# Flamingo block: softmax denominators applied after the weighted values, with row sums from extra columns, 64-row scores, and a new order of work

### Which function is being tuned?

```python
q = split_heads(layernorm(x) @ W_q + b_q)        # 8 x 256 x 256 -> 16 heads of 16
k, v = split_heads(ctx @ W_k + b_k), split_heads(ctx @ W_v + b_v)   # 77 rows
scores = einsum('bhqd,bhkd->bhqk', q, k) / sqrt(16)
probs = softmax(scores, axis=-1)
out = einsum('bhqk,bhkd->bhqd', probs, v)
x = x + tanh(gate) * (concat_heads(out) @ W_o + b_o)
```

### What was edited?

The probabilities stay undivided. The block-diagonal values get eight more columns, which select the heads, so that a product gives the weighted values and the eight sums of each query together; for that the product is turned round, with the transposed probabilities stationary and 136 columns of values and selectors moving (two tiles of queries by five tiles of keys and heads, for each group of heads). VectorE takes the reciprocals of the sums and multiplies while it copies the result out of PSUM; TensorE transposes that result in four tiles for the output projection. The eight heads of a unit are split into two halves of four: the scores are two products of 64 rows (partitions 0 to 63 and 64 to 127) and 308 columns in place of products of 128 rows and 512 and 104 columns, and the blocked keys are half as wide. Queries and the context tile have two buffers, the output projection runs two batches late, and all five engines have a new order. VectorE's step is now: units 0 to 3 in order (maximum, subtraction), the first division behind unit 0, statistics for the batch after next, the residual of the batch before last and its statistics behind unit 1, then both normalisations and the second division behind unit 3. The second layer norm's constants are folded (one GpSimd operation of the pair takes another form).

```diff
+HG = HT // 2
+KC = KV * HG
+VW = P + HT
...
-        v_blk = sb("v_blk", [P, KT * PT, P])
+        v_blk = sb("v_blk", [P, KT * PT, VW])
...
-        q_t = sb("q_t", [P, KT, S])
+        q_t = sb("q_t", [P, 2, KT, S])
...
-        kb = sb("kb", [P, 2, KT, SC])
+        kb = sb("kb", [P, 2, KT, KC])
...
-        def by_row(p):
-            return p[:, 0:SC].rearrange("p (n h) -> p n h", h=HT)
+        def by_half(p):
+            return p[:, 0:SC].rearrange("p (n g h) -> p g n h", g=2, h=HG)
+        def score_halves(i):
+            return score[i][:].rearrange("p (g c) -> p g c", g=2)[:, :, 0:KC]
...
-            def scores(g, b, u, first):
+            def scores(g, par, u, first):
                 dt, qt = divmod(u, 2)
                 if not (first and u < 2):
                     pe.wait_ge(sub_done, 4 * g + u - 1)
-                for c in range(0, SC, 512):
-                    w = min(512, SC - c)
-                    last = nc.tensor.matmul(score[u % 2][:, c:c + w], q_t[:, dt, qt * P:(qt + 1) * P],
-                                            kb[:, b % 2, dt, c:c + w], start=True, stop=True)
+                for hg in range(2):
+                    rows = slice(hg * HG * HD, (hg + 1) * HG * HD)
+                    last = nc.tensor.matmul(score[u % 2][:, hg * 512:hg * 512 + KC], q_t[rows, par, dt, qt * P:(qt + 1) * P],
+                                            kb[rows, par, dt, :], start=True, stop=True)
                 last.then_inc(s_psum, 1)
             def prob_transposes(g, u):
-                pe.wait_ge(norm_done, 4 * g + u + 1)
+                pe.wait_ge(exp_done, 4 * g + u + 1)
                 if not (isinstance(g, int) and g == 0 and u == 0):
                     pe.wait_ge(pt_ready, 8 * g + 2 * u)
                 for grp, tiles in enumerate(((0, 1, 2), (3, 4))):
...
                 pe.wait_ge(pt_ready, 8 * g + 4 * dt + 4)
                 pe.wait_ge(v_in[dt], 16 * HT * (g + 1))
-                for j in range(PT):
-                    last = nc.tensor.matmul(bank[1][:, dt * S:(dt + 1) * S], v_blk[:, dt * PT + j, :],
-                                            prob_t[:, dt * PT + j, :], start=j == 0, stop=j == PT - 1)
+                for qt in range(HALVES):
+                    for j in range(PT):
+                        last = nc.tensor.matmul(bank[1][:, qt * VW:(qt + 1) * VW], prob_t[:, dt * PT + j, qt * P:(qt + 1) * P],
+                                                v_blk[:, dt * PT + j, :], start=j == 0, stop=j == PT - 1)
                 last.then_inc(pv_psum, 1)
-            def project_out(g):
+            def out_transposes(g):
+                pe.wait_ge(oq_ready, KT * g + KT)
+                transpose4(bank[0], o_q).then_inc(ot_psum, 1)
...
+            def attention_step(layer, b, n, par):
                 g = b + B * layer
                 start = layer == 0 and n == 0
-                settled = n is None or n >= 2
-                pe.wait_ge(qt_ready, KT * g + 1)
+                some = n != 0
+                two = n is None or n >= 2
+                three = n is None or n >= 3
+                final_step = n == B - 1
+                pe.wait_ge(qt_ready, KT * g + KT)
                 pe.wait_ge(kb_ready, g + 1)
-                scores(g, b, 0, start)
-                pe.wait_ge(qt_ready, KT * g + KT)
-                pe.wait_ge(v_ready, g + 1)
-                if n != 0:
+                scores(g, par, 0, start)
+                if some:
+                    prob_transposes(g - 1, 2)
+                if two:
+                    if three:
+                        pe.wait_ge(stage_ready, staged(layer, g - 3))
+                    out_transposes(g - 2)
+                if layer == 1 and three:
+                    route_logits(g - 3, bank[1][:, HALVES * VW:])
+                if some:
+                    if n == 1:
+                        pe.wait_ge(v_ready, g + 1)
                     weighted_values(g - 1, 0)
-                    prob_transposes(g - 1, 2)
-                scores(g, b, 1, start)
-                if n != 0:
+                scores(g, par, 1, start)
+                if some:
                     prob_transposes(g - 1, 3)
+                if some:
+                    pe.wait_ge(oq_ready, KT * g - 1)
                 else:
-                    values(g + 1)
-                if settled:
+                    pe.wait_ge(v_ready, g + 1)
+                if layer == 1 and three:
+                    pe.wait_ge(logit_done, b - 2)
+                if not final_step:
+                    values(g + 1, 1 - par)
+                if two:
+                    pe.wait_ge(ot_ready, g - 1)
+                if not final_step:
+                    norm_t(g + 1)
+                if two:
+                    if not final_step:
+                        pe.wait_ge(v_ready, g + 2)
+                    project_out(g - 2, bank[1])
+                scores(g, par, 2, start)
+                prob_transposes(g, 0)
+                if not final_step:
+                    queries(g + 1)
+                else:
+                    pe.wait_ge(x_new, g - 1)
+                    weighted_values(g - 1, 1)
+                scores(g, par, 3, start)
+                prob_transposes(g, 1)
+                if some and not final_step:
+                    if two:
+                        pe.wait_ge(x_new, g - 1)
+                    else:
+                        pe.wait_ge(v_ready, g + 2)
+                    weighted_values(g - 1, 1)
+                if final_step:
+                    out_transposes(g - 1)
+                    pe.wait_ge(ot_ready, g)
+                if two:
+                    if not final_step:
+                        pe.wait_ge(qt_ready, KT * g + 2 * KT)
                     norm2_t(g - 2)
-                scores(g, b, 2, start)
-                if n != 0:
-                    weighted_values(g - 1, 1)
-                prob_transposes(g, 0)
-                if layer == 1 and settled:
-                    route_logits(g - 2, b - 2)
-                scores(g, b, 3, start)
-                if n != 0:
-                    project_out(g - 1)
-                if n != B - 1:
-                    if settled:
-                        pe.wait_ge(stage_ready, staged(layer, g - 2))
-                        if layer == 1:
-                            pe.wait_ge(logit_done, b - 1)
-                    norm_t(g + 1)
-                prob_transposes(g, 1)
-                if n != B - 1:
-                    queries(g + 1)
-                    if n != 0:
-                        pe.wait_ge(x_new, g)
-                        values(g + 1)
...
-                nc.vector.tensor_reduce(mx[:, u], of_heads(score[u % 2]), AX_X, ALU.max).then_inc(max_done, 1)
+                of = mx[:, u].rearrange("p (g h) -> p g h", g=2)
+                nc.vector.tensor_reduce(of, score_halves(u % 2).rearrange("p g (n h) -> p g h n", h=HG), AX_X, ALU.max).then_inc(max_done, 1)
                 dve.wait_ge(max_done, 4 * g + u + 1)
                 if not start:
                     dve.wait_ge(pt_psum, 8 * g - 8 + 2 * u + 2)
-                nc.vector.tensor_tensor(by_row(prob[u]), by_row(score[u % 2]), mx[:, u].unsqueeze(1).to_broadcast([P, KV, HT]),
-                                        ALU.subtract).then_inc(sub_done, 1)
-            def sums(g, u):
-                dve.wait_ge(exp_done, 4 * g + u + 1)
-                nc.vector.tensor_reduce(total[:, u], of_heads(prob[u]), AX_X, ALU.add).then_inc(sum_done, 1)
-                dve.wait_ge(sum_done, 4 * g + u + 1)
-                nc.vector.reciprocal(recip[:, u], total[:, u]).then_inc(recip_done, 1)
-            def add_attention(layer, b, g):
+                nc.vector.tensor_tensor(by_half(prob[u]), score_halves(u % 2).rearrange("p g (n h) -> p g n h", h=HG),
+                                        of.unsqueeze(2).to_broadcast([P, 2, KV, HG]), ALU.subtract).then_inc(sub_done, 1)
+            def normalise_out(g, dt):
+                dve.wait_ge(pv_psum, KT * g + dt + 1)
+                pv = bank[1][:, 0:HALVES * VW].rearrange("p (q c) -> p q c", q=HALVES)
+                nc.vector.reciprocal(recip[:], pv[:, :, P:]).then_inc(recip_done, 1)
+                dve.wait_ge(recip_done, KT * g + dt + 1)
+                nc.vector.tensor_tensor(o_q[:, :, dt * P:(dt + 1) * P].rearrange("p q (h d) -> p q h d", d=HD),
+                                        pv[:, :, 0:P].rearrange("p q (h d) -> p q h d", d=HD),
+                                        recip[:].unsqueeze(3).to_broadcast([P, HALVES, HT, HD]), ALU.mult).then_inc(oq_ready, 1)
...
-                nc.vector.memset(v_blk[:], 0.0).then_inc(v_zero, 1)
+                nc.vector.tensor_copy(v_blk[:, :, P:], head_sel[:].unsqueeze(1).to_broadcast([P, KT * PT, HT]))
+                nc.vector.memset(v_blk[:, :, 0:P], 0.0).then_inc(v_zero, 1)
...
-                        kb[:, b % 2, dt, :].rearrange("p (n h) -> p n h", h=HT),
```

(153 more changed lines are left out.)

261 lines of the change are left out of this document (140 added, 121 removed).

### Where does the old version spend its time?

The page is one execution under the profiler, slowest core; times in us unless marked ns, Lnnn a source line. Parts: engine busy times, 40 slices in busy tenths (PEclk is TensorE's granted clock), DMA queues, the critical chain, the costliest instruction groups (busy, mean ns, idle before and its releaser), DMA issues.

```text
span 978.2 us, 17477 instructions
## 1 busy us (share of the span) xinstructions
PE 888.4 (91%) x5476; PEld 796.0 (81%) x5476; DVE 634.8 (65%) x1221; ACT 429.9 (44%) x940; POOL 391.4 (40%) x381
## 2 busy tenths in 40 slices
PE   5888888899977888888899998999999999999996
PEld 3666666799975676666688898999999999999985
DVE  3899998455556999997754545373646464555556
ACT  2444545377753444445223435262626253534430
POOL 5666765477765766663567100202020101010100
PEclk9999999899999999999999999999999999999998
DMA  5423223266650000001211205141413231323152
GB/s 200 162 66 125 65 65 128 87 206 216 198 158 14 12 10 11 10 13 48 86 55 64 82 23 147 61 122 43 117 50 113 68 112 67 102 75 107 56 172 86
DMA packets 78547, 88.10 MB, mean 90 GB/s; under 512 B 35288, under 2 KB 50550, under 8 KB 78384
## 3 DMA queue, kind: packets, MB, share of 16 engines
q1 hardware_dynamic: 74960, 81.13, 26.7%
q0 software_dynamic: 3552, 6.55, 1.9%
HBM read 65.34 MB, written 23.63 MB: 91 GB/s over the span
## 4 chain that ended last, share of the span: by engine, by line
PE 63%; DVE 23%; issue 5%; ACT 3%; DMA 3%; POOL 1%; SPq 1%; DVEq 0%; POOLq 0%; ACTq 0%
PE score L253 11%; PE score L254 11%; PE score L255 11%; PE bank_p L253 7%; PE bank_p L254 6%; PE bank_p L255 6%; DVE total L1164 5%; DVE mx L1155 4%; DVE xn L1119 3%; DVE prob L1159 2%; DMA raw<-w_second_d 2%; PE bank L526 2%; PE score L507 2%; DVE xn L1139 1%; DVE stats L1094 1%
## 5 line engine op out<-in xcount | busy, mean ns | idle before, releaser
L966 ACT ACTIVATE silu<-score 128x366 f32<-128x366 f32 (+1 forms) x144 | 72.5, 504 | 276.9 <-PE score L255 276.9
L1762 POOL DMA_INDIRECT slots_out<-yh,home_of x42 | 40.8, 972 | 350.1 <-DVE yh L1407 347.9
L1281 DVE TENSOR_TENSOR prod<-silu,score 128x366 f32<-128x366 f32 (+1 forms) x144 | 82.1, 570 | 117.5 <-ACT silu L966 117.4
L253 PE MATMUL score<-xe_hi,w_hi 128*128 128x366 f32 x448 | 148.1, 330 | 2.9 <-DVE prod L1281 2.9
L254 PE MATMUL score<-xe_lo,w_hi 128*128 128x366 f32 x448 | 148.1, 331 | 0.0
L255 PE MATMUL score<-xe_hi,w_lo 128*128 128x366 f32 x448 | 147.6, 330 | 0.0
L253 PE MATMUL bank_p<-w_hi,hid_hi 128*122 128x256 f32 (+1 forms) x464 | 133.0, 287 | 7.5 <-DVE residual L1363 6.2
L254 PE MATMUL bank_p<-w_lo,hid_hi 128*122 128x256 f32 (+1 forms) x464 | 131.4, 283 | 0.0
L255 PE MATMUL bank_p<-w_hi,hid_lo 128*122 128x256 f32 (+1 forms) x464 | 131.0, 282 | 0.0
L1604 POOL TENSOR_TENSOR prob<-prob,recip 128x616 f32<-128x616 f32 x64 | 97.1, 1519 | 74.5 <-DVE recip L1166 74.4
L847 ACT ACTIVATE prob<-prob 128x616 f32<-128x616 f32 x64 | 45.9, 717 | 114.4 <-DVE prob L1159 113.8
(11 more groups left out here) (173 smaller groups left out, 2030.6 us busy)
## 6 DMA issues: line engine op xcount, KB each, us to landing
raw<-w_second_d SPq DMA_DIRECT2D x108, 256.0 KB, 2.7
raw<-w_first_d SPq DMA_DIRECT2D x72, 256.0 KB, 3.4
slot_rows<-yh SPq DMA_DIRECT2D x8, 771.0 KB, 3.4
yh<-slot_rows SPq DMA_DIRECT2D x8, 734.9 KB
v_blk<-values SPq DMA_DIRECT2D x256, 5.0 KB, 1.9
slots_out<-yh SPq DMA_DIRECT2D x8, 512.0 KB, 4.2
wa<-attn_w_d SPq DMA_DIRECT2D x8, 256.0 KB, 4.0
yh<-slots_out SPq DMA_DIRECT2D x4, 512.0 KB, 7.8
```

What stands on the lines that cost most here:

```text
L253: nc.tensor.matmul(o, a_hi, b_hi, start=start, stop=False)
L966: nc.scalar.activation(silu[0:rows_n, buf, 0:width], src, ACT.Silu).then_inc(silu_done, 1)
L1281: nc.vector.tensor_tensor(prod[0:rows_n, buf, 0:width], silu[0:rows_n, buf, 0:width], up, ALU.mult).then_inc(gu_free, 1)
L1762: nc.gpsimd.indirect_dma_start(out=ye, out_offset=bass.IndirectOffsetOnAxis(ap=home_of[:, e, j:j + 1], axis=0), in_=y_out[:, j, :], in_off ...
```

### How fast was the old version?

| what | before |
|---|---|
| median of 3 runs | 986.83 us |
| the profiled execution's own time | 979.97 us |
| its span in the trace | 978.2 us |
| TensorE (PE) busy over the span | 888.4 us (91%) |
| VectorE (DVE) busy | 634.8 us (65%) |
| ScalarE (ACT) busy | 429.9 us (44%) |
| GpSimd (POOL) busy | 391.4 us (40%) |
| chain that ended last, by engine | PE 63%; DVE 23%; issue 5%; ACT 3%; DMA 3% |

### What happened to the run time?

The edit saved 3.2% of the run time.

The changed kernel takes 952.33 us, the median of 10 runs (947.56 to 957.58), against 983.32 us for the kernel before in 10 runs (978.16 to 990.08). The ratio is 0.9676, with a 95% interval of 0.9644 to 0.9708: 31 us faster. The profiled execution took 950.23 us.

The account below looks back on a forecast made before the run. VectorE was taken to bound the attention, with TensorE the limit once VectorE is relieved. Sixteen steps 2.4 us shorter give 38 us, less some 3 us of longer drain: 35 us off, 952 us, range 928 to 974 us.

Parts of the forecast that it names:

- VectorE bounds the attention: First-layer attention step of 19.6 us: VectorE busy 18.3 us, TensorE 16.9 us; once VectorE is relieved, TensorE becomes the limit.
- VectorE's remaining work: Attention step: 5.8 us of sums and reciprocals go, 1.2 us of divisions come, leaving VectorE near 13.7 us.
- TensorE's additions: Attention step: weighted products at most 1.0 us more, four output transposes up to 0.6 us, counted as 1.1 us together.
- The 64-row scores: Attention scores: if the two halves run partly side by side, a quarter of 4 x 1.23 us saved, 1.2 us.
- An even gain in both layers: Attention steps: each of sixteen takes 2.4 us less, 38 us in all.
- 0.4 us of waits left in a step: Attention step: TensorE needs about 16.8 us, and 0.4 us of waits make it 17.2 us.
- The longer drain: Ends of the layers' attention: the later projection leaves a longer drain, some 3 us over both layers.
- The rival: Single bank for weighted values, values and projection: four 1 us waits, step 20.8 us, kernel 1006 us; slower has chance 0.07.

### Why was the prediction right, and which of its terms were not?

**The main cause.** The kernel became faster because VectorE, the limit of the attention's steps, no longer sums the probabilities. With these sums and their reciprocals put back into the changed kernel, unused, it took 984.88 us, no less than the kernel before (983.32 us); with the sums alone left out of the kernel before, in its old order, it took 950.05 us, as little as the changed kernel (952.33 us), though GpSimd kept its multiplication and TensorE its wider scores. Not all of what the sums cost is VectorE's time itself: with them put back, four second-layer steps took 16.4 us more than in the changed kernel, 10.2 us of which would be there at full clock, by the two steps that had it, and 6.2 us came with a granted clock of 0.86 in the other two; TensorE had waited 2.7 to 3.1 us before each of the four. The forecast of 952 us rested on this step, that VectorE bounds the attention and that TensorE takes over once VectorE is relieved, and it was right: VectorE's busy share in the second layer's steps fell from 92% to 68%, TensorE's rose from 86% to 96%. That 952 us was met within 0.4 us is luck: the forecast took 35 us from a kernel before of 986.83 us, and measured are 31 us from 983.32 us.

**VectorE's remaining work was overestimated.** The forecast left it 13.7 us a step: 18.3 less 5.8 for the sums, plus 1.2 for the two divisions. The divisions took 2 x 0.68 = 1.4 us, close to that. But the first layer's normalisations of 128x256 also shrank, from a mean of 1180 ns to 410 ns; with four a step that is another 3.1 us, and 18.3 - 5.8 + 1.4 - 3.1 gives 10.8 us. Measured it is (17.05 + 19.62) / 60 x 18.8 = 11.5 us. It did no harm to the forecast, since VectorE was off the limit in either case.

**TensorE's additions were about as forecast.** The forecast allowed 1.1 us a step for the extra columns and the transposes of the output. From its start to that of the next operation a weighted product took 2.18 us before and 2.41 us after (67.56 to 69.97), so the two of a step cost 0.5 us more, and the four transposes hold TensorE 0.44 us (67.12 to 67.56): 0.9 us together in the first layer. Part of that is the price of the 64-row scores: with all 128 rows the weighted product took 2.32 us.

**The 64-row scores looked better than forecast and gave less.** The forecast took a quarter off the scores, 1.2 us a step. A unit's scores hold TensorE 0.72 us, against 1.06 to 1.15 us before, so by themselves they save 1.4 us a step or more. But with all 128 rows in each product TensorE was busy 18.0 us a second-layer step at full clock, against 17.3 us, so 0.7 us a step is all that the form saves: the transposes behind the scores took 0.60 us in place of 0.54 and a weighted product 2.41 in place of 2.32. Why they take longer is not shown. Over sixteen steps 0.7 us is 12 us, and 8.6 us of it show: the kernel with all 128 rows took 960.92 us. In the kernel before the 64-row scores gave some 5 us alone (975.27 us, with VectorE still busy 92% of the second layer's steps), and nothing on top of leaving the sums out (951.31 against 950.05 us), where TensorE waited 8.4 us in 90 us for the blocked values from memory.

**An even gain in both layers was wrong.** The forecast took 2.4 us off each of sixteen steps, 38 us. From first scores to last the second layer lost 29.5 us and the first layer 10.5 us, 40 us together, so the sum of the steps came out by luck, from two errors of opposite sign. A second-layer step fell by 3.3 us (21.4 to 18.1). It had been longer to begin with; the forecast had read first-layer steps alone. Some 0.5 us of the 3.3 is the clock, which was 0.92 in two of five steps before. A first-layer step fell by 0.7 us (19.5 to 18.8), and by 1.2 us where the clock was full. The step that failed there is the forecast's 0.4 us of waits left in a step: TensorE waited 9.3 us from 60 to 150 us, 1.9 us a step. The change had made a new wait: GpSimd computes the second normalisation's factor only behind the remainder of a weight piece, which waits for ScalarE, and TensorE stood idle up to 1.8 us a step for the normalised rows, 8.3 us of the 9.3. With the two small operations moved ahead of the remainder that wait fell to 1.9 us, the first layer's step to 17.1 us, which is the forecast's 17.2, and the kernel to 943.27 us, while the second layer's step stayed at 18.1 us.

**The longer drain was underestimated.** The forecast gave it some 3 us over both layers. From a layer's last scores to the next product that both kernels have, the changed kernel takes 4.5 us more in the first layer and 4.8 us in the second, 9.3 us in all. In each of the two drains TensorE waits 3.6 us for ScalarE's copy of the transposed output.

**The rival did not happen.** The forecast's way to the slower side was four waits of 1 us a step at the bank that is handed from the weighted values to the values and the projection. From 60 to 150 us TensorE's only waits at that bank were for ScalarE, 1.0 us in all and none over 0.3 us.

**What the new order itself is worth is not settled.** No run has the new order with the old way to the denominators and without their cost on VectorE. What is shown is that it does not hide VectorE's sums (984.88 us with them), and that the old order without any sums is no slower than the full change. At full clock the changed kernel with the sums put back took 18.5 to 18.7 us a first-layer step, the kernel before 19.4 to 19.6 us, so the rest of the change, 64-row scores included, is worth about 1 us there.

### What carries over to other kernels?

Relieve the engine whose queue is full before the one with the larger total: here TensorE had the larger total, 91% of the span, but in the attention's steps VectorE was the busier one, and one reduction per unit decided the time. Test such a reading by putting the removed work back with its result unused, and by leaving it out of the old kernel; the two runs bracket the cause without a rewrite. Read the granted clock of each stretch beside the result, since waits that come back can bring a slower clock with them. After an engine is relieved, look again at each queue's order: a two-operation factor behind an unrelated 1.27 us operation took 1.7 of the 2.4 us that a first-layer step could gain.

### What did the runs show of the hardware?

One VectorE operation changed its time threefold with what GpSimd did beside it. In the kernel before, the normalisation of 128x256 lasted between 364 and 1583 ns in one and the same shape. Timeline of the kernel before, GpSimd and then VectorE at the same moment:

```profile
99.27 2.51 POOL L1596 TENSOR_TENSOR kb<-k_t,head_mask 128x616 f32 x2
99.28 2.65 DVE L1119 TENSOR_SCALAR xn<-residual,mv,rstd 128x256 f32 x2
```

The two normalisations took 2.65 us, about as long as the two GpSimd operations that ran beside them. Of the 48 normalisations of that line in the whole trace, the 25 that took 1335 ns or more had a GpSimd operation of over 0.6 us beside them for most of their time, and the 11 that had none took 401 to 414 ns; 12 that had one took 364 to 411 ns all the same. In the changed kernel, whose normalisations mostly meet an idle GpSimd, the mean is 410 ns. VectorE's sums are not the cause: with the sums left out of the kernel before the mean was still 1007 ns, and with them put back into the changed kernel it was 399 ns. The maximum and the subtraction, which read PSUM, took 0.78 to 0.80 us in both. The Trainium skill says, in SBUF — State Buffer, section "SBUF: two separate sides", that VectorE and GpSimd share a pair of ports as an exclusive lock: a GpSimd operation, or a VectorE operation in a 2-port mode or (against a GpSimd operation that reads SBUF) with two inputs from SBUF, whichever starts first, gets the pair for the whole instruction and the other fully blocks. The long normalisations above, 1335 to 1583 ns, agree with it; whether they run in such a mode, and why 12 others stayed short, no run here shows.

Two 64-row products of 32-bit floats on the two halves of the partitions do overlap, but not fully: a unit's two products hold TensorE 0.72 us, against 1.03 to 1.12 us when each is taken over all 128 rows, a factor of 1.4 to 1.6. And the operations behind them took 0.06 to 0.09 us longer, which gave about half of it back.
In the second layer TensorE's granted clock was lower where it had waited more. In the changed kernel's steps it was 1.00, with 3.2 us of waits in 72.4 us. From 330 to 420 us it was 0.96 in the kernel before, where TensorE's waits sum to 12.1 us, 0.92 with the sums put back (12.7 us) and 0.88 with the 64-row scores alone in the old order (15.1 us). The sum of the waits alone does not settle it: in the first layer the kernel before waited 13.0 us from 60 to 150 us, none over 1.6 us, and its clock stayed at 1.00. What a lower clock costs is seen from step to step of one kernel: 20.6 us at 1.00 and 23.9 us at 0.86 with the sums put back, 18.3 us at 1.00 and 20.2 us at 0.92 in the changed kernel's first layer. What each of the measured differences would be at one and the same clock was not measured.
